# Expert tiles that add their rows to the result in memory, in place of scratch rows that are summed at the end

## The chip, the cores and the metric

One core of one Trainium2 chip runs the kernel. The metric is device time in microseconds (us), the median of the runs. Before the change it is 645.72 us (three runs, 644.44 to 645.94).

## What is computed

64 graphs of 128 nodes with 128 features go through one attention layer with an adjacency mask, and then every node (8192 tokens) through a mixture of 16 experts, of which it takes two:

```python
x = x + gnn(layernorm(x), adj, ...)            # 8 heads of 16, per graph; masked softmax; Wo
# experts, on layernorm(x)
probs = softmax(x @ gate_w + gate_b)
top_probs, top_idx = top_k(probs, 2)            # two experts per token
dispatch = sum(one_hot(top_idx) * top_probs / sum(top_probs))
hidden = silu(x @ w1[e]) * (x @ w2[e])          # 128 -> 256, for each expert e
expert_out = hidden @ w3[e]                     # 256 -> 128
x = x + sum_e(expert_out[e] * dispatch[e])
```

So each row of the result is the row after attention (called x2 here, kept in `x_all`) plus two weighted expert rows.

## The kernel before

**Attention, steps -5 to 64.** `run_steps` runs one software pipeline over the 64 graphs on all engines. Graph g's x2 is finished by VectorE at step g + 2 (L751, semaphore `x2_done`). GpSimd then scatters the normalised rows of each graph, with their gate and their destination index in two more columns, into regions of a memory tensor `slots` (`xs`), one region per expert, by two indirect DMAs per graph (L437, `scatter_graph`). On the side GpSimd splits the expert weights in two parts.

**Lists.** A tile is 128 rows of one region, so of one expert. There are 144 tiles (`NT`). The first 88 (`NT1`) are listed when 52 graphs (`SNAP`) have been scattered, in the order of the experts; the rest are listed when all graphs are, again from expert 0 on. `list_done` on VectorE writes each tile's weight column (`w_at`) and its first row (`row_at`, L653). Tiles behind the last real one read a block of fill rows, whose index lies beyond the bound of the scatter, so that nothing is written.

**Tiles.** `run_tiles` runs a second pipeline. SyncE loads tile t into one of 16 buffers `tile_in` (`load_tile`, L338 and L339: wait, load of the row number from SBUF into a register, DMA). TensorE transposes it (L1018, two steps ahead), does three products with w1 and w2 (L1211, L1213, L1216), a transpose (L1235) and the product with w3 (L1224), ScalarE weighs it with the gate into `tile_out` (L982, in the trace "probs", whose memory it uses), and GpSimd scatters the 128 rows to the scratch tensor `expert_rows` (`ys`) by an indirect DMA (`scatter_tile`, L474), each to a place of its own, so that no two scatters touch the same row. The load of tile t + 16, and ScalarE's write of tile t + 16, wait for the landing of tile t's scatter (`tile_scattered`). The order on GpSimd is written by hand: tile 0, then the two DMAs of graph 59, tiles 1 to 5, and after each of tiles 5, 6, 7 and 8 (`LIST_A` on) the two DMAs of one of the last four graphs, then tiles 9 and on, with a loop from tile 16. SyncE, between its loads of tiles 63 and 64, writes 16 blocks of fill rows behind the regions (L353) and waits for them and for the second list.

**End.** SyncE waits until all scatters have landed (L364), loads the scratch rows in 16 chunks of 512 KB (L368, L372), VectorE adds the two rows of each token (L880) and adds the sum to x2 (L883), and SyncE stores the chunk to `out` (L373).

Of the kernel before, what the change touches and what calls it, by code (L numbers as in the profile page):

```python
# [19 lines left out]
I32 = mybir.dt.int32  # L20
# [21 lines left out]
def graph_attention_moe(nc, x, adj, wq, bq, wk, bk, wv, bv, wo, bo, gate_w, gate_b, w1, w2, w3, out):  # L42
# [15 lines left out]
    CHUNK = 4  # L58
    PAIRS = 8


    LAG = 4
    TILE_LOOP = RING + LAG
# [26 lines left out]
    ONE_BANK = 12  # L90
    LOADED_FIRST = 4 * RING
    assert NT1 > LOADED_FIRST and SNAP_STEP >= T_LOOP_END and LIST_COLUMN + 2 * NT1 <= 512 and LIST_D < ONE_BANK < TILE_LOOP

# [9 lines left out]
    xs = nc.dram_tensor("slots", (E * REGION + P, ROW), F32, kind="Internal").ap()  # L103
    ys = nc.dram_tensor("expert_rows", (TOPK * TOKENS, D), F32, kind="Internal").ap()

    with ExitStack() as ctx:
        def sb(name, shape, dt=F32):
            return ctx.enter_context(nc.sbuf_tensor(name, shape, dt))

        def sem(name):  # L110
            return ctx.enter_context(nc.semaphore(name))
# [5 lines left out]
        with ExitStack() as first_use:  # L117
# [56 lines left out]
        expert_f, row_f = sb("expert_f", [1, NT]), sb("row_f", [1, NT])  # L174
        w_at, row_at = (sb(n, [1, NT], I32) for n in ("w_at", "row_at"))
        fill = sb("fill", [P, ROW])

# [7 lines left out]
        tile_out = probs[:, :, :, :].rearrange("p b h n -> p (b h) n")  # L185

        pair_rows = w12_sb[:, 0:PAIRS * CHUNK * TOPK * D].rearrange("p (r g d) -> p r g d", r=PAIRS, g=CHUNK)
        pair_sum = sb("pair_sum", [P, 2, CHUNK, D])

# [13 lines left out]
            "left_a", "left_b", "taken_done", "behind_done", "behind_rows", "begun_done",  # L203
            "passed_done", "table_psum", "table_f", "table_done", "regions_filled",
            "w12_hi_done", "w12_lo_done", "tile_T_psum", "tile_T_hi_done", "tile_T_lo_done", "gemm1_psum", "silu_done",
            "hidden_done", "hT_psum", "hT_done",
            "gemm2_psum", "tile_out_done", "pair_added", "sum_done", "out_stored", "apart",
# [3 lines left out]
        tile_scattered = [sem(f"tile_scattered{u}") for u in range(RING)]  # L211
        pair_loaded = [sem(f"pair_loaded{u}") for u in range(PAIRS)]

# [54 lines left out]
        def routed(t, k):  # L268

            if k % QUAD or (static(t) and t < 8):  # L270
                return None
            return (k // QUAD) % 2, quad_count(t, 8)

        def one_bank(n):
# [28 lines left out]
        def _(sp):  # L303
# [31 lines left out]
            def load_tile(t, u, first_lap):  # L335
                if not first_lap:
                    wait_apart(sp, tile_scattered[u], t - u)
                row = sp.value_load(row_at[0:1, bass.ds(t, 1)], min_val=0, max_val=FILL_ROW)  # L338
                sp.dma_start(tile_in[:, u, :], xs[bass.ds(row, P), :]).then_inc(tile_loaded[u], 16)  # L339


            for u in range(LAP):
# [19 lines left out]

            for u in range(RING):
                sp.wait_ge(tile_scattered[u], 16 * (NT // RING))  # L364
            ys_v = ys[0:TOPK * TOKENS, :].rearrange("(c p g k) d -> c p g (k d)", g=CHUNK, p=P, k=TOPK)
            out_v = out.rearrange("(c g) n d -> c n g d", g=CHUNK)
            for c in range(min(PAIRS, NCHUNK)):
                sp.dma_start(pair_rows[:, c % PAIRS], ys_v[c]).then_inc(pair_loaded[c % PAIRS], 16)  # L368
            for c in range(NCHUNK):
                sp.wait_ge(s["sum_done"], c + 1)  # L370
                if c + PAIRS < NCHUNK:
                    sp.dma_start(pair_rows[:, c % PAIRS], ys_v[c + PAIRS]).then_inc(pair_loaded[c % PAIRS], 16)  # L372
                sp.dma_start(out_v[c], xa[:, c * CHUNK:(c + 1) * CHUNK, :]).then_inc(s["out_stored"], 16)  # L373
            sp.wait_ge(s["out_stored"], 16 * NCHUNK)

        @block.gpsimd
        def _(pool):
# [16 lines left out]
            g_.iota(tile_row0[:, :], [[P, NT]], base=0, channel_multiplier=0, allow_small_or_imprecise_dtypes=True)  # L394
            g_.iota(dest[:, :, :], [[TOPK, QUAD], [1, TOPK]], base=0, channel_multiplier=TOPK * QUAD,
                    allow_small_or_imprecise_dtypes=True).then_inc(s["const_zeroed"], 1)
# [8 lines left out]

            g_.iota(fill[:, D + 1:D + 2].bitcast(I32), [[1, 1]], base=TOPK * TOKENS, channel_multiplier=1)
            g_.tensor_scalar(region_base[:, :], region_base[:, :], float(P), None, ALU.mult)
# [7 lines left out]
            def fill_rows(quads, made, at):  # L415

                ring = slice(QUAD * at, QUAD * at + QUAD)
                wait_apart(pool, s["gates_done"], made)
                wait_apart(pool, s["dest_done"], quads)
                g_.tensor_copy(rows[:, ring, :, D], gates[:, at, :, :])  # L420
                g_.tensor_copy(rows[:, ring, :, D + 1].bitcast(I32), dest[:, :, :]).then_inc(s["rows_made"], 1)
                wait_apart(pool, s["rows_made"], made)
                g_.tensor_scalar(dest[:, :, :], dest[:, :, :], float(QUAD * P * TOPK), None, ALU.add
                                 ).then_inc(s["dest_done"], 1)
# [81 lines left out]
        @block.vector  # L506
        def _(dve):
# [135 lines left out]
            def list_done(n):  # L643

                at = slice(0, NT1) if n == 1 else slice(NT1, NT)
                nt = at.stop - at.start
                dve.wait_ge(s["table_psum"], n)
                v.tensor_scalar(expert_f[:, at], qk_bank[0:1, LIST_COLUMN:LIST_COLUMN + nt], float(E - 1), None, ALU.min)
                v.tensor_tensor(row_f[:, at], qk_bank[0:1, LIST_COLUMN + nt:LIST_COLUMN + 2 * nt], tile_row0[:, 0:nt], ALU.add
                                ).then_inc(s["table_f"], 1)  # L650
                dve.wait_ge(s["table_f"], n)
                v.tensor_scalar(w_at[:, at], expert_f[:, at], float(DOWN), None, ALU.mult).then_inc(s["table_done"], 1)
                v.tensor_scalar(row_at[:, at], row_f[:, at], float(FILL_ROW), None, ALU.min).then_inc(s["table_done"], 1)  # L653

            def split_tile(g, b):
# [220 lines left out]

            for c in range(NCHUNK):
                xc = x_all[:, c * CHUNK * D:(c + 1) * CHUNK * D].rearrange("p (g d) -> p g d", d=D)
                dve.wait_ge(pair_loaded[c % PAIRS], 16 * (c // PAIRS + 1))
                v.tensor_tensor(pair_sum[:, c % 2], pair_rows[:, c % PAIRS, :, 0:D], pair_rows[:, c % PAIRS, :, D:2 * D],  # L880
                                ALU.add).then_inc(s["pair_added"], 1)
                dve.wait_ge(s["pair_added"], c + 1)
                v.tensor_tensor(xc, xc, pair_sum[:, c % 2], ALU.add).then_inc(s["sum_done"], 1)  # L883

        @block.scalar
        def _(act):
# [80 lines left out]
            def tile_step(t, k):  # L967
# [9 lines left out]
                if not static(g) or 0 <= g < NT:  # L977
                    u = (k - 3) % RING
                    act.wait_ge(s["gemm2_psum"], g + 1)
                    if not static(g) or g >= RING:  # L980
                        act.wait_ge(tile_scattered[u], g - u)
                    a.activation(tile_out[:, u, :], bank[4 if one_bank(g) else 4 + (k + 1) % 2][:, 0:D], ACT.Copy,  # L982
                                 scale=tile_in[:, u, D:D + 1]).then_inc(s["tile_out_done"], 1)
# [289 lines left out]
```

## Time and profile before

| | |
|---|---|
| median of three runs | 645.72 us |
| the profiled execution, its own time | 647.71 us |
| its span in the trace | 645.9 us |
| attention and routing, until the first result scatter | 0 to 380 us |
| tiles, first to last result scatter landed | 380 to 610.3 us |
| closing reads, sums and stores | 610.3 to 645.9 us |
| TensorE busy | 575.0 us (89%) |
| GpSimd busy | 409.9 us (63%) |

PE is TensorE's matmul, PEld its weight loads, DVE VectorE, ACT ScalarE, POOL GpSimd and SP SyncE; a "q" behind a name (POOLq, SPq) is the engine's sequencer, which hands instructions to the engine. L474 is line 474 of the kernel. Times are us from the start of the span. DMAs are shown from their issue to their landing. In a chain, "issue" is time in which the engine waited for nothing that the profile shows.

### The profile page before, as it was taken

What the parts mean: (1) busy time and instruction counts of PE and PEld (TensorE: products, weight loads), DVE (VectorE), ACT (ScalarE), POOL (GpSimd) and SP (SyncE); (2) the same over time, 40 slices, a digit from 0 to 9 for tenths busy, and PEclk for the clock granted to TensorE, in tenths of its full rate; (3) what the DMA queues carried; (4) which work ended last, traced back from release to release, by engine and by line L of the source; (5) the groups of instructions that cost most, each with busy time, mean ns of one, the idle gap of its engine ahead of it and who ended that gap; (6) DMA issues with size and microseconds to landing.
All of it is one profiled execution on the core that took longest, in us unless ns stands there. A gap on an engine that the chain in (4) does not pass through costs nothing.

```text
span 645.9 us, 21063 instructions
## 1 busy us (share of the span) xinstructions
PE 575.0 (89%) x4692; PEld 493.4 (76%) x4693; DVE 498.6 (77%) x1858; ACT 448.0 (69%) x1922; POOL 409.9 (63%) x587
## 2 busy tenths in 40 slices
PE   3999999999999999999999789999989999999400
PEld 3787888887887888878888578889878898898400
DVE  4789999998998999989999757566646666666284
ACT  1998999998998988989898625556545565565200
POOL 4223878787777776877787676777646666657500
PEclk9999999999999999999999969999989999999855
DMA  6994000000000000000002212333433332222199
GB/s 188 289 333 131 28 27 27 27 31 24 25 25 27 25 26 26 25 27 21 29 26 52 64 46 68 88 101 103 115 90 94 91 87 77 79 69 72 53 390 344
DMA packets 55832, 56.02 MB, mean 87 GB/s; under 512 B 8623, under 2 KB 45239, under 8 KB 55760
## 3 DMA queue, kind: packets, MB, share of 16 engines
q1 hardware_dynamic: 47056, 38.34, 20.7%
q0 software_dynamic: 8704, 16.93, 7.9%
q14 instruction: 53, 0.43, 0.2%
q8 instruction: 19, 0.31, 0.2%
HBM read 33.00 MB, written 23.28 MB: 87 GB/s over the span
## 4 chain that ended last, share of the span: by engine, by line
PE 71%; DMA 7%; issue 7%; SPq 6%; DVE 4%; ACT 3%; POOL 1%; POOLq 0%; ACTq 0%; DVEq 0%
PE bank L1068 15%; PE bank L1076 8%; PE bank L1224 7%; PE bank L1089 5%; PE bank L1211 4%; PE bank L1213 4%; PE bank L1061 4%; PE bank L1216 4%; DMA w_sb<-expert_rows 4%; PE bank L1235 4%; PE bank L1160 3%; PE bank L1183 2%; SPq L338 2%; PE bank L1123 2%; PE bank L1018 2%
## 5 line engine op out<-in xcount | busy, mean ns | idle before, releaser
L908 ACT ACTIVATE probs<-bank,neg_max 128x128 f32<-128x128 f32 x512 | 182.5, 376 | 13.5 <-DVE neg_max L696 11.9
L474 POOL DMA_INDIRECT expert_rows<-probs,tile_in x144 | 140.2, 974 | 76.0 <-issue 52.3
L437 POOL DMA_INDIRECT slots<-rows,slot x128 | 131.3, 1026 | 38.4 <-issue 38.4
L1068 PE MATMUL bank<-k_parity,q_pairs 128*128 128x256 f32 x512 | 134.0, 384 | 0.0
L836 DVE TENSOR_TENSOR q_pairs<-q_pairs,bank 128x256 f32<-128x256 f32 x144 | 60.6, 421 | 79.0 <-ACT q_pairs L975 78.6
L975 ACT ACTIVATE q_pairs<-bank 128x256 f32<-128x256 f32 x144 | 55.4, 385 | 89.1 <-PE bank L1216 88.6
L908 ACT ACTIVATION_READ_ACCUMULATOR probs<-bank,neg_max 128x1 f32 x512 | 109.2, 213 | 0.0
L447 POOL TENSOR_TENSOR rstd<-var_eps,neg_half 128x2 f32<-128x2 f32 x71 | 53.4, 752 | 70.8 <-DVE var_eps L818 70.4
L1224 PEld LDWEIGHTS bank<-w_sb,probsT 128*128 128x128 f32 x576 | 87.7, 193 | 12.5 <-issue 0.2
L1068 PEld LDWEIGHTS bank<-k_parity,q_pairs 128*128 128x128 f32 x512 | 88.0, 192 | 7.2 <-issue 0.2
L1224 PE MATMUL bank<-w_sb,probsT 128*128 x576 | 88.8, 277 | 0.0
L696 DVE TENSOR_REDUCE neg_max<-bank 128x4 f32<-128x512 f32 x128 | 87.4, 683 | 1.2 <-PE bank L1068 1.2
L917 ACT COPY probsT<-bank 128x512 f32<-128x512 f32 x128 | 78.3, 612 | 6.9 <-PE bank L1076 6.4
L1211 PE MATMUL bank<-w_hi,tile_T_hi 128*128 x144 | 70.5, 490 | 8.2 <-ACT tile_T_hi L893 7.1
L1076 PE MATMUL bank<-ident,probs 128*128 128x128 f32 x512 | 77.1, 273 | 0.4 <-ACT probs L908 0.2
L1076 PEld LDWEIGHTS bank<-ident,probs 128*128 128x128 f32 x512 | 63.1, 141 | 13.7 <-ACT probs L908 2.9
L843 DVE COPY probsT<-bank 128x256 f32<-128x256 f32 x144 | 61.1, 424 | 6.9 <-PE bank L1235 6.8
L982 ACT ACTIVATE probs<-bank,tile_in 128x128 f32<-128x128 f32 x144 | 52.9, 368 | 10.8 <-PE bank L1224 2.5
L1213 PE MATMUL bank<-w_lo,tile_T_hi 128*128 x144 | 58.1, 403 | 0.0
L1216 PE MATMUL bank<-w_hi,tile_T_lo 128*128 x144 | 57.5, 400 | 0.0
L1235 PE MATMUL bank<-ident,q_pairs 128*128 128x128 f32 x288 | 56.3, 278 | 0.0
L712 DVE SCALAR_TENSOR_TENSOR q_pairs<-bank,bqkv,pair_of 128x512 f32<-128x512 f32 x64 | 47.7, 746 | 2.9 <-PE bank L1171 1.5
(147 smaller groups left out, 1230.5 us busy)
## 6 DMA issues: line engine op xcount, KB each, us to landing
tile_in<-slots SPq DMA_DIRECT2D x144, 65.0 KB, 1.9
w_sb<-expert_rows SPq DMA_DIRECT2D x16, 512.0 KB, 8.1
w_sb<-in_L_ffn_w SPq DMA_DIRECT2D x2, 2048.0 KB, 18.7
out<-x_all SPq DMA_DIRECT2D x16, 256.0 KB, 7.2
expert_rows<-probs,tile_in POOLq DMA_INDIRECT x144, 2.3
slots<-rows,slot POOLq DMA_INDIRECT x128, 2.4
slots<-fill SPq DMA_DIRECT2D x17, 65.0 KB
x_all<-in_x SPq DMA_DIRECT2D x1, 512.0 KB, 4.3
```

Source lines behind the costliest of these rows:

```text
L437: g_.indirect_dma_start(out=xs, out_offset=bass.IndirectOffsetOnAxis(ap=slot[:, at, u, c:c + 1], axis=0), in_=rows[:, ring, c, :], in_offs ...
L474: g_.indirect_dma_start(out=ys, out_offset=bass.IndirectOffsetOnAxis(ap=tile_in[:, u, D + 1:D + 2].bitcast(I32), axis=0), in_=tile_out[:, ...
L696: v.tensor_reduce(neg_max[:, k % 2, 4 * h:4 * h + 4], score_bank[2 * (k % 2) + h][:, :].rearrange("p (a n) -> p a n", a=4), AX.X, ALU.max, ...
L908: ex = a.activation(probs[:, k % 2, head, :], score_bank[2 * (k % 2) + h][:, i * P:(i + 1) * P], ACT.Exp, bias=neg_max[:, k % 2, head:head ...
L917: a.copy(probsT[:, 4 * h:4 * h + 4, :], score_bank[2 * ((k + 1) % 2) + h][:, :].rearrange("p (h n) -> p h n", h=4)).then_inc(s["pt1_done" ...
L1068: last = mm(at[:, 2 * j * P:2 * (j + 1) * P], q_pairs[:, k % 2, 2 * h + j, :], k_parity[:, k % 2, :, :].rearrange("p a n -> p (a n)"), sta ...
L1076: last = tr(score_bank[2 * ((k + 1) % 2) + h][:, i * P:(i + 1) * P], probs[:, (k + 1) % 2, 4 * h + i, :], ident[:, :])
L1211: mm(bank[b][:, :], tile_T_hi[:, b, :], w12_hi[:, bass.ds(2 * col, UP)], start=True, stop=False)
L1213: mm(bank[b][:, :], tile_T_hi[:, b, :], w12_lo[:, bass.ds(2 * col, UP)], start=False, stop=False)
L1216: mm(bank[b][:, :], tile_T_lo[:, b, :], w12_hi[:, bass.ds(2 * col, UP)], start=False, stop=True).then_inc(s["gemm1_psum"], 1)
L1224: last = mm(bank[4 if one_bank(g) else 4 + b][:, 0:D], hiddenT[:, b, c * P:(c + 1) * P], w3_sb[:, bass.ds(col + c * D, D)], start=(c == 0) ...
L1235: last = tr(bank[2 if one_bank(g) else 2 + b][:, c * P:(c + 1) * P], hidden[:, b, c * P:(c + 1) * P], ident[:, :])
```

## The change

The scratch tensor, its 16 reads and the sums go away. Each chunk of x2 is stored to `out` as soon as its four graphs are done. A tile's scatter then goes to `out` itself, by token number, and adds (`compute_op=ALU.add`). A token occurs once within an expert and once in each of two experts, so tiles of one expert may be in flight together and tiles of different experts may not: the first tile of an expert waits until all earlier scatters have landed, any other tile only for the fourth before it (`FLIGHT`). The wait's count comes from a table `landed_at` that VectorE writes with the lists and that GpSimd reads into a register for each tile from tile 7 on; tiles 1 to 6 each wait for the one before.

```diff
-    ys = nc.dram_tensor("expert_rows", (TOPK * TOKENS, D), F32, kind="Internal").ap()
+    out_rows = out.rearrange("g n d -> (g n) d")
...
+        def landed_count(t, k):
+            return 16 * (t // FLIGHT + 1) if static(t) else (t - k % FLIGHT + FLIGHT) * (16 // FLIGHT)
...
             def load_tile(t, u, first_lap):
                 if not first_lap:
-                    wait_apart(sp, tile_scattered[u], t - u)
+                    wait_apart(sp, tile_landed[u % FLIGHT], landed_count(t - RING, u))
...
+            def store_chunk(c):
+                sp.wait_ge(s["x2_done"], (c + 1) * CHUNK)
+                sp.dma_start(out_v[c], xa[:, c * CHUNK:(c + 1) * CHUNK, :]).then_inc(s["out_stored"], 16)
+            for c in range(SNAP // CHUNK):
+                store_chunk(c)
...
-            for t in range(LOADED_FIRST):
-                load_tile(t, t % RING, t < RING)
+            for t in range(RING):
+                load_tile(t, t, True)
+            for c in range(SNAP // CHUNK, NCHUNK):
+                store_chunk(c)
+            for t in range(RING, LOADED_FIRST):
+                load_tile(t, t % RING, False)
...
-            for c in range(min(PAIRS, NCHUNK)):
-                sp.dma_start(pair_rows[:, c % PAIRS], ys_v[c]).then_inc(pair_loaded[c % PAIRS], 16)
-            for c in range(NCHUNK):
-                sp.wait_ge(s["sum_done"], c + 1)
-                if c + PAIRS < NCHUNK:
-                    sp.dma_start(pair_rows[:, c % PAIRS], ys_v[c + PAIRS]).then_inc(pair_loaded[c % PAIRS], 16)
-                sp.dma_start(out_v[c], xa[:, c * CHUNK:(c + 1) * CHUNK, :]).then_inc(s["out_stored"], 16)
+            for j in range(FLIGHT):
+                sp.wait_ge(tile_landed[j], 16 * (NT // FLIGHT))
             sp.wait_ge(s["out_stored"], 16 * NCHUNK)
...
             def scatter_tile(t, u):
                 wait_apart(pool, s["tile_out_done"], t + 1)
+                wait_apart(pool, tile_landed[u % FLIGHT], landed_count(t - FLIGHT, u))
+                if static(t) and t < 2 * FLIGHT - 1:
+                    for j in range(1, min(FLIGHT, t + 1)):
+                        pool.wait_ge(tile_landed[(t - j) % FLIGHT], landed_count(t - j, u - j))
+                else:
+                    behind = pool.value_load(landed_at[0:1, bass.ds(t, 1)], min_val=0, max_val=16 * (NT // FLIGHT))
+                    ahead = pool.snap(behind + 16, min_val=16, max_val=16 * (NT // FLIGHT)) if u % FLIGHT else None
+                    for j in range(1, FLIGHT):
+                        wait_apart(pool, tile_landed[(u - j) % FLIGHT], ahead if u % FLIGHT >= j else behind)
                 g_.indirect_dma_start(
-                    out=ys, out_offset=bass.IndirectOffsetOnAxis(ap=tile_in[:, u, D + 1:D + 2].bitcast(I32), axis=0),
+                    out=out_rows, out_offset=bass.IndirectOffsetOnAxis(ap=tile_in[:, u, D + 1:D + 2].bitcast(I32), axis=0),
                     in_=tile_out[:, u, :], in_offset=None,
-                    bounds_check=TOPK * TOKENS - 1, oob_is_err=False).then_inc(tile_scattered[u], 16)
+                    bounds_check=TOKENS - 1, oob_is_err=False, compute_op=ALU.add).then_inc(tile_landed[u % FLIGHT], 16)
...
+            pool.wait_ge(s["out_stored"], 16 * (SNAP // CHUNK))
+            pool.wait_ge(s["landed_done"], 1)
             scatter_tile(0, 0)
...
+            pool.wait_ge(s["out_stored"], 16 * NCHUNK)
+            pool.wait_ge(s["landed_done"], 2)
             with pool.Fori(RING, NT - RING + 1, RING) as t:
...
             def list_done(n):
+                v.tensor_tensor(first_f[:, lo:hi], expert_f[:, lo:hi], expert_f[:, lo - 1:hi - 1], ALU.not_equal
+                                ).then_inc(s["first_done"], 1)
+                dve.wait_ge(s["first_done"], n)
+                v.scalar_tensor_tensor(landed_at[:, lo:hi], first_f[:, lo:hi], 16.0, landed_all[:, lo:hi], ALU.mult, ALU.add
+                                       ).then_inc(s["landed_done"], 1)
...
-            for c in range(NCHUNK):
-                dve.wait_ge(pair_loaded[c % PAIRS], 16 * (c // PAIRS + 1))
-                v.tensor_tensor(pair_sum[:, c % 2], pair_rows[:, c % PAIRS, :, 0:D], pair_rows[:, c % PAIRS, :, D:2 * D],
-                                ALU.add).then_inc(s["pair_added"], 1)
-                dve.wait_ge(s["pair_added"], c + 1)
-                v.tensor_tensor(xc, xc, pair_sum[:, c % 2], ALU.add).then_inc(s["sum_done"], 1)
```

The destination index is now the token number (`dest` and the fill rows), a constant table `landed_all` is made at the start, and ScalarE's wait before it writes `tile_out` again goes to `tile_landed` as SyncE's does.

## Rows read from the trace of the kernel before

**Rows 1.** Page: busy time of the engines; tenths of the DMA queues by slice.
```profile
PE 575.0 (89%) x4692; PEld 493.4 (76%) x4693; DVE 498.6 (77%) x1858; ACT 448.0 (69%) x1922; POOL 409.9 (63%) x587
...
DMA  6994000000000000000002212333433332222199
```

**Rows 2.** Last stretch: busy (count) of PE, PEld, DVE, ACT, POOL; clock, DMA, GB/s.
```profile
612.00:646.00 34.00, 0.00 (x0) 0.00 (x0) 21.50 (x32) 0.00 (x0) 0.00 (x0) 0.50 1.03 367
```

**Rows 3.** Chain that ended last, at its end: start us, us, what.
```profile
605.89 0.03 POOLq L474
...
608.17 2.14 DMA expert_rows<-probs,tile_in
...
610.33 0.03 SPq L364
```

**Rows 4.** GpSimd in order of time, from the first result scatter.
```profile
379.96 1.14 POOL L474 DMA_INDIRECT expert_rows<-probs,tile_in  x1 [0.97 <-ACT probs L982]
...
383.96 0.97 POOL L474 DMA_INDIRECT expert_rows<-probs,tile_in  x1 [0.30 <-issue]
...
391.49 0.97 POOL L474 DMA_INDIRECT expert_rows<-probs,tile_in  x1 [1.21 <-ACT probs L982]
...
396.43 0.97 POOL L474 DMA_INDIRECT expert_rows<-probs,tile_in  x1 [0.30 <-issue]
...
398.98 0.97 POOL L437 DMA_INDIRECT slots<-rows,slot  x1 [0.30 <-issue]
400.26 0.97 POOL L474 DMA_INDIRECT expert_rows<-probs,tile_in  x1 [0.30 <-ACT probs L982]
```

**Rows 5.** Chain, 405 to 420 us: start us, us, what.
```profile
410.49 2.56 DMA expert_rows<-probs,tile_in
...
414.08 3.14 DMA tile_in<-slots
...
417.26 0.33 PE bank L1018
```

**Rows 6.** Page: a DMA queue; DMA issues with KB each, us to landing.
```profile
q0 software_dynamic: 8704, 16.93, 7.9%
...
tile_in<-slots SPq DMA_DIRECT2D x144, 65.0 KB, 1.9
...
out<-x_all SPq DMA_DIRECT2D x16, 256.0 KB, 7.2
expert_rows<-probs,tile_in POOLq DMA_INDIRECT x144, 2.3
```

**Rows 7.** Chain, 431 to 432 us: SyncE's sequencer on one tile load.
```profile
431.27 0.02 SPq L219
...
431.33 0.27 SPq L338
...
431.64 0.15 SPq L338
...
431.86 0.04 issue
```

**Rows 8.** Chain, 427 to 500 us: SyncE at the second list; w3 products behind it.
```profile
461.22 0.35 SPq L339
...
474.96 1.87 DMA tile_in<-slots
...
488.46 0.45 PE bank L1224 x4
...
498.68 0.45 PE bank L1224 x4
```

**Rows 9.** Stretches around a pause of TensorE, columns as in Rows 2.
```profile
472.00:476.80 4.80, 2.46 (x17) 2.06 (x15) 1.91 (x6) 1.75 (x6) 3.20 (x4) 1.00 0.18 55
476.80:481.20 4.40, 4.32 (x17) 3.67 (x18) 1.66 (x5) 1.17 (x4) 0.29 (x1) 0.61 0.24 63
```

**Rows 10.** VectorE in order of time: the last graph's result before the tiles.
```profile
368.04 0.28 DVE L751 TENSOR_TENSOR x_all<-bank,x_all 128x128 f32<-128x128 f32 x1
```

More of the change, by code:

```diff
@@ L58, in graph_attention_moe @@
     CHUNK = 4
-    PAIRS = 8
-    LAG = 4
+    LAG, FLIGHT = 4, 4
     TILE_LOOP = RING + LAG
@@ L91, in graph_attention_moe @@
     LOADED_FIRST = 4 * RING
+    assert SNAP % CHUNK == 0 and RING % FLIGHT == 0 and NT % RING == 0
     assert NT1 > LOADED_FIRST and SNAP_STEP >= T_LOOP_END and LIST_COLUMN + 2 * NT1 <= 512 and LIST_D < ONE_BANK < TILE_LOOP
@@ L175, in graph_attention_moe @@
         w_at, row_at = (sb(n, [1, NT], I32) for n in ("w_at", "row_at"))
+        first_f, landed_all = sb("first_f", [1, NT]), sb("landed_all", [1, NT])
+        landed_at = sb("landed_at", [1, NT], I32)
         fill = sb("fill", [P, ROW])
@@ L203, in graph_attention_moe @@
             "left_a", "left_b", "taken_done", "behind_done", "behind_rows", "begun_done",
-            "passed_done", "table_psum", "table_f", "table_done", "regions_filled",
+            "passed_done", "table_psum", "table_f", "table_done", "first_done", "landed_done", "regions_filled",
             "w12_hi_done", "w12_lo_done", "tile_T_psum", "tile_T_hi_done", "tile_T_lo_done", "gemm1_psum", "silu_done",
             "hidden_done", "hT_psum", "hT_done",
-            "gemm2_psum", "tile_out_done", "pair_added", "sum_done", "out_stored", "apart",
+            "gemm2_psum", "tile_out_done", "out_stored", "apart",
         )}
@@ L210, in graph_attention_moe @@
         tile_loaded = [sem(f"tile_loaded{u}") for u in range(RING)]
-        tile_scattered = [sem(f"tile_scattered{u}") for u in range(RING)]
-        pair_loaded = [sem(f"pair_loaded{u}") for u in range(PAIRS)]
+        tile_landed = [sem(f"tile_landed{j}") for j in range(FLIGHT)]
         def wait_apart(eng, semaphore, count):
@@ L336, in load_tile @@
                 if not first_lap:
-                    wait_apart(sp, tile_scattered[u], t - u)
+                    wait_apart(sp, tile_landed[u % FLIGHT], landed_count(t - RING, u))
                 row = sp.value_load(row_at[0:1, bass.ds(t, 1)], min_val=0, max_val=FILL_ROW)
                 sp.dma_start(tile_in[:, u, :], xs[bass.ds(row, P), :]).then_inc(tile_loaded[u], 16)
+            out_v = out.rearrange("(c g) n d -> c n g d", g=CHUNK)
+            def store_chunk(c):
[3 more added lines that the diff above has]
+                store_chunk(c)
             for u in range(LAP):
@@ L360, in _ @@
                     load_tile(t + k, k, False)
[L363 to L366, printed above, removed]
-            for c in range(min(PAIRS, NCHUNK)):
-                sp.dma_start(pair_rows[:, c % PAIRS], ys_v[c]).then_inc(pair_loaded[c % PAIRS], 16)
-            for c in range(NCHUNK):
-                sp.wait_ge(s["sum_done"], c + 1)
-                if c + PAIRS < NCHUNK:
-                    sp.dma_start(pair_rows[:, c % PAIRS], ys_v[c + PAIRS]).then_inc(pair_loaded[c % PAIRS], 16)
-                sp.dma_start(out_v[c], xa[:, c * CHUNK:(c + 1) * CHUNK, :]).then_inc(s["out_stored"], 16)
+            for j in range(FLIGHT):
+                sp.wait_ge(tile_landed[j], 16 * (NT // FLIGHT))
             sp.wait_ge(s["out_stored"], 16 * NCHUNK)
@@ L394, in _ @@
             g_.iota(tile_row0[:, :], [[P, NT]], base=0, channel_multiplier=0, allow_small_or_imprecise_dtypes=True)
-            g_.iota(dest[:, :, :], [[TOPK, QUAD], [1, TOPK]], base=0, channel_multiplier=TOPK * QUAD,
+            g_.iota(landed_all[:, :], [[16, NT // FLIGHT], [0, FLIGHT]], base=-16, channel_multiplier=0,
+                    allow_small_or_imprecise_dtypes=True)
+            g_.iota(dest[:, :, :], [[P, QUAD], [0, TOPK]], base=0, channel_multiplier=1,
                     allow_small_or_imprecise_dtypes=True).then_inc(s["const_zeroed"], 1)
@@ L404, in _ @@
                              pattern=[[1, E]], channel_multiplier=-1)
-            g_.iota(fill[:, D + 1:D + 2].bitcast(I32), [[1, 1]], base=TOPK * TOKENS, channel_multiplier=1)
+            g_.iota(fill[:, D + 1:D + 2].bitcast(I32), [[1, 1]], base=TOKENS, channel_multiplier=1)
             g_.tensor_scalar(region_base[:, :], region_base[:, :], float(P), None, ALU.mult)
@@ L422, in fill_rows @@
                 wait_apart(pool, s["rows_made"], made)
-                g_.tensor_scalar(dest[:, :, :], dest[:, :, :], float(QUAD * P * TOPK), None, ALU.add
+                g_.tensor_scalar(dest[:, :, :], dest[:, :, :], float(QUAD * P), None, ALU.add
                                  ).then_inc(s["dest_done"], 1)
@@ L653, in list_done @@
                 v.tensor_scalar(row_at[:, at], row_f[:, at], float(FILL_ROW), None, ALU.min).then_inc(s["table_done"], 1)
+                lo, hi = max(at.start, 1), at.stop
+                v.tensor_tensor(first_f[:, lo:hi], expert_f[:, lo:hi], expert_f[:, lo - 1:hi - 1], ALU.not_equal
[3 more added lines that the diff above has]
+                                       ).then_inc(s["landed_done"], 1)
             def split_tile(g, b):
@@ L980, in tile_step @@
                     if not static(g) or g >= RING:
-                        act.wait_ge(tile_scattered[u], g - u)
+                        act.wait_ge(tile_landed[u % FLIGHT], landed_count(g - RING, u))
                     a.activation(tile_out[:, u, :], bank[4 if one_bank(g) else 4 + (k + 1) % 2][:, 0:D], ACT.Copy,
```

3 lines of the change are left out of this document (removed).

## The prediction

> **What bounds the kernel now.** I read the page first: TensorE is busy 89% of the span and GpSimd 63% [rows 1], but these are means over three stages, so I took the stages one by one. Attention lasts to 380 us; the change hardly enters it. In the tiles TensorE sets the pace: the chain holds one w3 product per tile, and from the one at 488.46 to the one seven tiles later at 498.68 it takes 10.22 us, 1.46 us a tile [rows 8]. The last stretch has no matmul and 367 GB/s: reads, sums and stores [rows 2]. The chain's end shows where it begins: the last result scatter is issued at 608.17, lands 2.14 us later, SyncE sees it at 610.33, and all behind it, to 645.9, is the closing pass [rows 3]. That is 35.6 us.
>
> Then GpSimd in order of time. When it has a backlog it issues an indirect DMA every 1.28 us: 0.97 busy and 0.30 between [rows 4]. From a tile's scatter at 396.43 over two slot scatters, the second with no wait ahead of it, to 398.98, and to the next tile's at 400.26, which asks for `tile_out`, the steps are the same 1.28. The sequencer runs ahead: it passes the last move of L474 at 605.89, 2.3 us before that DMA starts [rows 3]. So a tile costs GpSimd 1.28 of TensorE's 1.46 us, a spare of only 0.18. It is already late once: the scatter of tile 11 (410.49) lands after 2.56, its buffer's next load is issued at 414.08 and lands at 417.22, and TensorE's transpose stands right behind it [rows 5]. The buffers allow TensorE some 6 tiles of lead over a late GpSimd, and no more.
>
> **The change, part by part.**
>
> *Closing pass:* removed, -35.6 us. What remains is the landing of the last scatter and about 1 us of waits.
>
> *Stores of x2:* 16 chunks of 256 KB, 7.2 us each to landing in the busy closing pass [rows 6]. They now lie in attention, where the 16 queues are nearly idle (0 tenths, [rows 1]). The last graph's x2 is ready at 368.3 [rows 10]; 7.2 later, at 375.5, all is stored, before the first scatter at 379.96 [rows 4] and long before tile 16, behind which it is asked for. On SyncE the first 13 stand ahead of the tile loads, which wait for graph 52's scatters anyway; the last three stand ahead of the load of tile 16, which waits for the scatter of tile 0 in any case. Cost: nothing; if that cover failed, at most one 7.2.
>
> *Lists:* two small VectorE operations per list, on one partition. An operation of 128 columns takes 0.28 [rows 10]; two of them: +0.5 us once. The second list is made behind tile 8, with 80 tiles to go: nothing.
>
> *Sequencer of GpSimd, per tile:* added are a register load, four more waits each with an increment, and the arithmetic for two counts. SyncE does the same kind of work: from 431.33 to 431.90 the load (0.27), its arithmetic (0.15) and its assertion take 0.57 with their gaps, an increment 0.06 [rows 7]. I count 0.57 for the load, 4 x 0.1 for waits and increments, 0.26 for the sum with 16 and its assertion, 0.15 for the other count, and 0.13 that is there today: 1.5 us. The sequencer works beside the engine [rows 3], so the interval c is the larger of this and the engine's. From below: 1.28, if the sequencer is quicker than I think. From above: the accumulate needs a second source address for each row. If this adds half to the descriptor work, 0.97 becomes 1.46 and c is 1.46 + 0.30 = 1.76. I take c = 1.5.
>
> *Landing L of an accumulating scatter:* today 2.3 us [rows 6]. It must now read the row of `out` before it writes. No row shows that. From below 0 added (a gain has no reason: the same bytes are written), from above a whole tile load from memory, 1.9 us [rows 6], ahead of the write: L between 2.3 and 4.2. I take the middle, 3.2.
>
> The Trainium skill weighs this differently: "Collectives: The Full Stack" (The bandwidth ceiling: the fold count and why AG ≠ RS ≠ AR) says that a reducing transfer is slower because it emits two source descriptors per chunk, not because of the add. If only the queues' work doubles, 0.2 us is added, as software DMAs take 7.9% of 16 engines for 8704 packets, 94 ns each and 32 to a scatter [rows 6]: by the rule L would be 2.5 and the sum below 22 us lower. No row here shows which.
>
> *Ordering waits:* who is first? From the reference's inputs I counted the rows of each expert (2878 for the largest, 179 for the smallest), at 52 graphs and at the end, and built both lists: 138 real tiles and 6 fill tiles, and 29 that are the first of an expert: tiles 4, 9, and 27 more from 27 to 136. Such a tile starts L + 0.3 after the one before instead of c. Queued behind the waiting instruction are all later scatters and, up to tile 8, the slot scatters of the last graphs; who waits are the loads sixteen tiles on, and so TensorE.
>
> *The sum,* from the first scatter on, taking GpSimd as the bound. Tile 1 starts at 383.96 as now [rows 4]. Tiles 2 to 5 each wait for the one before: 4 x (L + 0.3) = 14.0, 397.96. Tile 6 comes 4.94 later, as 396.43 comes after 391.49, for the gates and two slot scatters lie between; tiles 7, 8 and 9 follow at 3 x 3.83 = 11.5 (396.43 to 400.26 is one such step), their landing waits being covered by the two slot scatters in each: 414.4. Then 134 tiles x c = 201.0 and 27 firsts x (L + 0.3 - c) = 27 x 2.0 = 54.0: 669.4. Last landing 3.2, end 1, lists 0.5: 674.1.
>
> One more pause: SyncE's last load of the old list is at 461.22, the next lands in 13.74 + 1.87 us [rows 8]. GpSimd's backlog of some 13 tiles covers it but for the refill of the pipeline, about 1 us (today, with no backlog, some 4.4). Sum: 675 us of span. Written out, 411 + 107c + 32L plus the pause. It is made against the span, 645.9; the profiled execution's own time is 647.71, 1.8 over it, and the median 645.72, 0.2 below it. So I take the sum as the time: 675.
>
> TensorE needs 134 x 1.46 = 196 in the same stretch; it is 59 us short of GpSimd's 255, so GpSimd is the bound, whatever TensorE does. I assume that the clock stays.
>
> **The rivals.**
>
> *Faster: the add is nearly free.* Both unknowns at their lower end, c = 1.28 and L = 2.3: 411 + 137 + 73.6 and the pause of 4.4 give 626 us, 20 faster. For it: the sequencer's lead [rows 3], and that the bytes of a scatter are few. Against: even then the 27 firsts cost 1.32 each, 36 us, which eats the closing pass. The point: with c = 1.28 the change breaks even at L = 2.95, with c = 1.5 at L = 2.3, today's value. Chance 0.15, and 0.04 for a result within 0.3% on the way there (0.3% is about what a measurement of this kernel can tell from no change).
>
> *GpSimd writes more descriptors.* c = 1.76 with L = 3.2: 411 + 188 + 102 + 1 = 702. For it: 0.97 us is spent on 128 rows today, so a share of it must grow with descriptors; against it: the tile's row adds no new index. Beside it stands the Trainium skill, "DMA: Bandwidth & Descriptors" (SWDGE vs HWDGE vs iDMA), by which software on GpSimd computes one pair of descriptors, a read and a write, for each DMA operation. No row here shows what a second read adds. Chance 0.20.
>
> *The register load does not run ahead.* If GpSimd must be idle for it, the 0.57 and what follows stand between two DMAs: c = 1.28 + 0.57 + 0.26 = 2.1, sum 411 + 225 + 102 + 1 = 739 us. Against: the sequencer's lead; but no GpSimd load is in the trace. Chance 0.08.
>
> *The clock falls.* From 472.00 to 476.80 TensorE was idle for 4.80 - 2.46 = 2.3 us; in the next 4.4 us the granted clock was 0.61, so mostly at the lower of its two levels (1.2 GHz) [rows 9]. A first tile makes it pause about as long. At 1.2 GHz a tile takes twice the 1.46 us, more than GpSimd's mean of 1.9. If half of the time went so, the mean is 2.2 a tile, 134 x 0.3 = 40 more: 715. Against: for an ordinary tile TensorE would pause only 0.4 us (1.9 - 1.46), and GpSimd's tiles in hand would cover a short slow stretch. Chance 0.05.
>
> *The waits do not do what they say:* were a boundary's wait ended by counts that are always reached, the 54 us fall away: 675 - 54 = 621. The counts in the diff are right as I work them out for both halves of a group of four; 0.02.
>
> **How the numbers follow.** The forecast, GpSimd as bound at c from 1.4 to 1.6 and L from 2.6 to 3.8, reaches from 645 to 705, with 0.46. Slower 0.79 (forecast, descriptors, load, clock), within 0.3% 0.04, faster 0.17. The range leaves out the outermost tenth of either side: 630 to 716.
>
> **What would show it.** The intervals of the result scatters on GpSimd in the loop: 1.28 (sequencer free), 1.5 (sequencer) or 1.76 with a longer busy time (descriptors). The landing of the result scatters in the DMA issues: 3.2. In the waits, GpSimd waiting on its own scatters some 29 times for about 2 us each; TensorE idle on tile loads all along. The granted clock by stretch. The end: no chain behind the last landing. The prediction is wrong if L stays below 2.6 with c at 1.3, or if c is near 2.

## The result and the profile after

The changed kernel takes 742.64 us (median of four runs, 742.09 to 744.12) against 645.08 beside it: 1.152 times the time before, 95% interval 1.150 to 1.155. I had forecast 675 with a range of 630 to 716. The direction was right, the size was not. Of the four executions of `plain_free_apart` below, one took 735.06 us at a granted clock of 0.752 where the other three had 0.984 to 0.987, so its median is that of the three.

From the page of the changed kernel (span; busy times; granted clock by slice; the software DMA queue; the costliest group; two DMA issues):

```profile
span 740.4 us, 22257 instructions
...
PE 620.3 (84%) x4692; PEld 517.6 (70%) x4693; DVE 483.7 (65%) x1830; ACT 453.2 (61%) x1922; POOL 493.1 (67%) x589
...
PEclk9999999999999999999979899997998988788995
...
q0 software_dynamic: 24832, 16.94, 16.7%
...
L500 POOL DMA_INDIRECT out<-probs,tile_in x144 | 223.7, 1553 | 121.7 <-issue 84.3
...
tile_in<-slots SPq DMA_DIRECT2D x144, 65.0 KB, 1.8
...
out<-probs,tile_in POOLq DMA_INDIRECT x144, 3.3
```

The result scatter is now L500. Its busy time on GpSimd is 1553 ns where it was 970 [rows 4], and its landing 3.3 us where it was 2.3 [rows 6]. The software queue moves the same bytes as before in 24832 packets, not 8704. The 128 slot scatters are unchanged at 32 packets each, 4096; the rest is 144 packets for each adding scatter where a plain one has 32. The last landing is the end of the span; the closing pass is gone as meant.

Stretches of the changed kernel, columns as in Rows 2:

```profile
0.00:380.00 380.00, 360.85 (x3261) 301.91 (x3263) 336.91 (x1385) 318.86 (x1502) 259.33 (x433) 0.98 0.26 76
...
420.00:460.00 40.00, 33.28 (x190) 28.14 (x190) 18.86 (x56) 17.61 (x56) 31.28 (x21) 0.91 0.51 66
460.00:500.00 40.00, 31.37 (x184) 25.20 (x183) 18.99 (x55) 17.57 (x56) 29.20 (x20) 1.00 0.48 62
500.00:540.00 40.00, 27.61 (x164) 24.53 (x162) 15.84 (x48) 14.65 (x48) 25.75 (x17) 0.83 0.57 82
```

Attention is as long as before: the first result scatter starts at 379.41 (379.96 before). From 420 to 540 us TensorE is busy 28 to 33 of 40 us.

GpSimd in order of time, the first tiles and the start of the steady part:

```profile
383.97 1.56 POOL L500 DMA_INDIRECT out<-probs,tile_in  x1 [0.30 <-issue]
388.17 1.54 POOL L500 DMA_INDIRECT out<-probs,tile_in  x1 [2.64 <-ACT probs L1010]
392.27 1.53 POOL L500 DMA_INDIRECT out<-probs,tile_in  x1 [2.55 <-ACT probs L1010]
...
419.22 1.58 POOL L500 DMA_INDIRECT out<-probs,tile_in  x1 [0.30 <-issue]
421.10 1.57 POOL L500 DMA_INDIRECT out<-probs,tile_in  x1 [0.31 <-issue]
422.98 1.55 POOL L500 DMA_INDIRECT out<-probs,tile_in  x1 [0.30 <-issue]
```

Tiles 1 to 5 follow each other in 4.0 to 4.2 us; tile 9 starts at 419.22. From there an ordinary tile takes 1.86 us: 1.55 busy and the same 0.30 between as before. And at the first tile of an expert:

```profile
556.60 1.55 POOL L500 DMA_INDIRECT out<-probs,tile_in  x1 [0.30 <-ACT probs L1010]
558.45 1.55 POOL L500 DMA_INDIRECT out<-probs,tile_in  x1 [0.30 <-issue]
562.82 1.55 POOL L500 DMA_INDIRECT out<-probs,tile_in  x1 [2.82 <-issue]
564.68 1.55 POOL L500 DMA_INDIRECT out<-probs,tile_in  x1 [0.30 <-issue]
```

From 558.45 to 562.82 is 4.37 us. The chain shows what lies in it, and in the second part the sequencer's round for an ordinary tile:

```profile
558.45 3.33 DMA out<-probs,tile_in
...
561.81 0.02 POOLq L221
...
562.08 0.03 POOLq L500
562.11 0.49 issue
...
562.82 0.07 POOL out L500
...
565.56 0.03 POOLq L500
565.59 0.49 issue
...
566.47 0.30 POOLq L496
...
567.31 0.03 POOLq L500
```

The scatter lands 3.33 us after its start. The sequencer sees it at 561.81, steps through the three waits, and hands the next scatter over at 562.08; the engine starts it at 562.82. So 1.04 us lie between landing and start, where I had 0.3. Below, the hand-over rows of two tiles in a row, 565.56 and 567.31, are 1.75 us apart: the sequencer's own work for one tile, with the load of the count (0.30) and a gap of 0.49 behind each hand-over. It is shorter than the engine's 1.86.

Of the time from the start of tile 9's scatter (419.22) to that of the last (736.34), 317.1 us, the 27 first tiles behind tile 9 take 116.3 (4.31 each) and the other 107 take 200.8 (1.88 each). That is nearly all of the answer; what remained was to find out what each of the two numbers is made of.

### The profile page after: what moved, and what is told of

Read it like the earlier page. It is cut to its first block, busy times and chain, and to the rows that moved or that the text cites. A ratio compares the mean times of both kernels' runs of the same rounds, so it can differ in the third digit from the quotient of the medians.

```text
span 740.4 us, 22257 instructions
## 1 busy us (share of the span) xinstructions
PE 620.3 (84%) x4692; PEld 517.6 (70%) x4693; DVE 483.7 (65%) x1830; ACT 453.2 (61%) x1922; POOL 493.1 (67%) x589
## 3 DMA queue, kind: packets, MB, share of 16 engines
q0 software_dynamic: 24832, 16.94, 16.7%
## 4 chain that ended last, share of the span: by engine, by line
PE 45%; issue 20%; DMA 17%; POOLq 8%; DVE 4%; POOL 3%; ACT 2%; SPq 1%; ACTq 0%; DVEq 0%
DMA out<-probs,tile_in 15%; PE bank L1096 13%; PE bank L1104 7%; POOLq L496 5%; PE bank L1117 4%; PE bank L1089 3%; PE bank L1188 2%; PE bank L1211 2%; PE bank L1151 2%; POOL out L500 2%; PE bank L1199 2%; PE bank L1198 2%; PE bank L1252 2%; ACT probs L936 1%; POOLq L221 1%
## 5 line engine op out<-in xcount | busy, mean ns | idle before, releaser
L500 POOL DMA_INDIRECT out<-probs,tile_in x144 | 223.7, 1553 | 121.7 <-issue 84.3
L1252 PEld LDWEIGHTS bank<-w_sb,probsT 128*128 128x128 f32 x576 | 96.2, 210 | 14.9 <-issue 0.2
L1046 PE MATMUL bank<-ident,tile_in 128*128 128x128 f32 x144 | 46.8, 326 | 66.0 <-DMA tile_in<-slots 62.2
L1252 PE MATMUL bank<-w_sb,probsT 128*128 x576 | 96.4, 294 | 0.0
L1239 PE MATMUL bank<-w_hi,tile_T_hi 128*128 x144 | 76.8, 533 | 13.6 <-issue 11.6
L1046 PEld LDWEIGHTS bank<-ident,tile_in 128*128 128x128 f32 x144 | 22.1, 154 | 80.0 <-DMA tile_in<-slots 74.2
L921 ACT CAST tile_T_hi<-bank 128x128 fp32r<-128x128 f32 x144 | 37.7, 262 | 62.0 <-PE bank L1046 61.1
L1244 PE MATMUL bank<-w_hi,tile_T_lo 128*128 x144 | 62.3, 432 | 0.0
```

The source lines that it names most:

```text
L500: g_.indirect_dma_start(out=out_rows, out_offset=bass.IndirectOffsetOnAxis(ap=tile_in[:, u, D + 1:D + 2].bitcast(I32), axis=0), in_=tile_o ...
L1046: tr(in_bank(g, b)[:, 0:P], tile_in[:, u, 0:D], ident[:, :]).then_inc(s["tile_T_psum"], 1)
L1239: mm(bank[b][:, :], tile_T_hi[:, b, :], w12_hi[:, bass.ds(2 * col, UP)], start=True, stop=False)
L1244: mm(bank[b][:, :], tile_T_lo[:, b, :], w12_hi[:, bass.ds(2 * col, UP)], start=False, stop=True).then_inc(s["gemm1_psum"], 1)
L1252: last = mm(bank[4 if one_bank(g) else 4 + b][:, 0:D], hiddenT[:, b, c * P:(c + 1) * P], w3_sb[:, bass.ds(col + c * D, D)], start=(c == 0) ...
```

## The experiments

The theory after the result, called "both" in the expectations: an adding scatter costs GpSimd's engine 1.55 us, and close behind it the sequencer needs 1.74; and each first tile costs landing plus 1.04. The rival: the engine alone counts, and the sequencer's work hides in its lead.

Several kernels below scatter to 16384 rows of their own ("apart"), which needs no order. They leave the sum of a token's two rows out of the result, and tiles 1 to 6 do not wait for each other. The main lines of their common edit:

```diff
-    out_rows = out.rearrange("g n d -> (g n) d")
+    ys = nc.dram_tensor("expert_rows", (TOPK * TOKENS, D), F32, kind="Internal").ap()
+    out_rows = ys
...
+                for k in range(TOPK):
+                    sp.dma_start(ys_v[c, k], xa[:, c * CHUNK:(c + 1) * CHUNK, :]).then_inc(s["out_stored"], 16)
...
-            g_.iota(dest[:, :, :], [[P, QUAD], [0, TOPK]], base=0, channel_multiplier=1,
+            g_.iota(dest[:, :, :], [[TOPK, QUAD], [1, TOPK]], base=0, channel_multiplier=TOPK * QUAD,
```

Each chunk of x2 is now stored three times in place of once, and the first scatter of these kernels starts 3 to 9 us later than the 379.4 of the changed kernel. That the stores are the cause was not tested; it has to be kept in mind when spans are compared.

### Plain scatters with all the ordering (`plain_ordered`)

```diff
-                    bounds_check=TOKENS - 1, oob_is_err=False, compute_op=ALU.add).then_inc(tile_landed[u % FLIGHT], 16)
+                    bounds_check=TOKENS - 1, oob_is_err=False).then_inc(tile_landed[u % FLIGHT], 16)
```

> The changed kernel with a plain scatter to the result in place of the adding one; all ordering waits and the table stay. The rows overwrite x2, so the sums are left out of the result. Theory 'both': the adding scatter keeps GpSimd's engine busy 1.55 us, and close behind it stands its sequencer, whose own round for one tile (load of the count, five waits, dispatch) took 1.74 us in the trace of the change. Then the engine's time falls to 0.97, the interval in the loop to 1.74 and not to 1.28, and a first tile starts 3.35 us after the one before (2.3 landing, 1.04 from landing to start). S9 about 414; 134 x 1.74 = 233; 27 x 1.6 = 43; landing and end 4: span about 694. Rival 'engine alone': the sequencer's work is hidden by running ahead; interval 1.28, 414 + 172 + 27 x 2.07 = 56 + 4: about 645.

Measured: 702.38 us, span 699.4, ratio to the kernel before 1.091 (1.088 to 1.094). GpSimd in order of time:

```profile
486.78 0.97 POOL L500 DMA_INDIRECT out<-probs,tile_in  x1 [0.80 <-ACT probs L1010]
488.54 0.97 POOL L500 DMA_INDIRECT out<-probs,tile_in  x1 [0.79 <-ACT probs L1010]
490.29 0.97 POOL L500 DMA_INDIRECT out<-probs,tile_in  x1 [0.78 <-ACT probs L1010]
```

The engine is busy 0.97 us again, yet an ordinary tile takes 1.76: the gap has grown to 0.79. At a first tile the chain of this kernel reads:

```profile
546.27 2.24 DMA out<-probs,tile_in
...
548.83 0.51 issue
...
549.56 0.07 POOL out L500
```

2.24 of landing and 1.05 from there to the start. The 27 first tiles take 3.33 each, 89.9 in all, the other 107 tiles 194.7, tile 9 starts at 411.43. "Both" gave 694, the engine alone 645. So even an add that cost nothing would have left the kernel 9% slower than before: the ordering alone, waits and sequencer's work, costs more than the closing pass of 35.6 us.

### Adding scatters without order, sequencer's work kept (`add_table_apart`)

The common edit, and a table whose counts are always reached:

```diff
-                v.scalar_tensor_tensor(landed_at[:, lo:hi], first_f[:, lo:hi], 16.0, landed_all[:, lo:hi], ALU.mult, ALU.add
+                v.scalar_tensor_tensor(landed_at[:, lo:hi], first_f[:, lo:hi], 0.0, landed_all[:, lo:hi], ALU.mult, ALU.add
```

> Adding scatters as in the change, but to 16384 rows of their own, each set to x2 beforehand, so that no order is needed; the table gives counts that are always reached, and tiles 1 to 6 do not wait for each other. The work of the sequencer is the same as in the change; only the waiting for other experts is gone. The sum of a token's two rows is left out. Both theories: interval 1.86 throughout, tile 9 at about 413; 134 x 1.86 = 249, landing and end 5: span 667. If instead the span stays above 700, the boundaries are not what I think, and the landing or TensorE's clock holds the tiles.

Measured: 673.10 us, span 671.4, ratio 1.044 (1.041 to 1.047). Its first scatter starts at 385.66, 6.3 later than in the change. The 27 tiles that were first now take 50.7 us in place of 116.3, and from the first scatter to tile 9, where tiles 1 to 6 had waited for each other, it is 31.0 us in place of 39.8. Together the ordering waits cost 65.6 + 8.8 = 74.4 us.

### Plain scatters without order, sequencer's work kept (`plain_table_apart`)

The common edit, the table whose counts are always reached, and the plain scatter.

> As add_table_apart, with plain scatters: what is left of the change is the sequencer's work per tile, without adds and without order; the sum of a token's two rows is left out. 'Both': the sequencer's round of 1.74 us sets the interval; 408 + 134 x 1.74 = 233 + 4: span 645. 'Engine alone': TensorE's pace of 1.46 us as before, span 612.

Measured: 655.78 us (six runs, 655.06 to 659.66), ratio 1.018 (1.016 to 1.020). The profiled execution is one of the two longest, 659.65, with a span of 657.9. GpSimd:

```profile
484.69 0.97 POOL L501 DMA_INDIRECT expert_rows<-probs,tile_in  x1 [0.77 <-ACT probs L1011]
486.42 0.97 POOL L501 DMA_INDIRECT expert_rows<-probs,tile_in  x1 [0.76 <-ACT probs L1011]
488.24 0.97 POOL L501 DMA_INDIRECT expert_rows<-probs,tile_in  x1 [0.85 <-issue]
```

No add, no order that ever waits, and still 1.73 to 1.82 us a tile with 0.97 of them busy. The sequencer is the bound of this kernel; the run without the load below bears this out. Of the 13 us over my figure about half, 6.8, lies ahead of tile 9, which starts at 414.83 where I had 408, after a first scatter at 388.49; the other half is a mean interval of 1.79 us where I had 1.74.

### Plain scatters without order and without the table (`plain_free_apart`)

The common edit, the plain scatter, and in `scatter_tile` the whole block of `behind` and `ahead` taken out.

> Plain scatters to rows of their own, no table and no waits for other experts (only for the fourth tile before); x2 is stored during attention, and there is no closing pass, so the sum of a token's two rows is left out. This prices the closing pass alone: 645.9 - 35.6 + 1.5, a span of 612. If the stores of x2 were not hidden in attention it would be some us longer, up to 7.

Measured: 616.36 us, span 613.6, ratio 0.959 (0.955 to 0.962), with a first scatter at 384.75. The closing pass was worth what I took it for, even with three stores a chunk, and against the kernel above the sequencer's work is worth 657.9 - 613.6 = 44 us of span, less some 4 of later start. By the medians it is 39 us.

### The load of the count, or the waits? (`plain_waits_apart`)

Plain scatters, apart; the three waits stay, on counts worked out from the loop's register:

```diff
-                    behind = pool.value_load(landed_at[0:1, bass.ds(t, 1)], min_val=0, max_val=16 * (NT // FLIGHT))
-                    ahead = pool.snap(behind + 16, min_val=16, max_val=16 * (NT // FLIGHT)) if u % FLIGHT else None
...
                     for j in range(1, FLIGHT):
-                        wait_apart(pool, tile_landed[(u - j) % FLIGHT], ahead if u % FLIGHT >= j else behind)
+                        wait_apart(pool, tile_landed[(u - j) % FLIGHT], landed_count(t - j - FLIGHT, u - j))
```

> As plain_table_apart (plain scatters, rows of their own, the sum of a token's two rows left out), with the three waits per tile kept but on counts worked out from the loop's register: the load of the count, its assertion and the sum with 16 are gone. If the load is what makes the sequencer's round 1.76 us, it falls by 0.57 + 0.2 to about 1.0 to 1.2, below TensorE's 1.46: span 616, as plain_free_apart (613.6). If the waits are, it stays above 645.

Measured: 616.44 us, span 611.4, ratio 0.958 (0.955 to 0.961). The same as with no waits at all. The chain at its end shows the sequencer's round:

```profile
605.58 0.03 POOLq L497
...
606.63 0.03 POOLq L497
```

From hand-over to hand-over it is 1.05 us, where it was 1.75 with the load. So it takes the load and what hangs on it to lift the sequencer over TensorE's 1.46 us; the waits alone do not. The load without the three waits was not run. An estimate from these rounds, 1.75 less three waits of 0.1, puts it at 1.45, just at TensorE's pace.

### Adding scatters without order and without the table (`add_free_apart`)

As `plain_free_apart`, with the adding scatter.

> As add_table_apart (adding scatters to rows of their own, the sum of a token's two rows left out), and now also without the load of the count and the waits for other experts on GpSimd's sequencer; only the wait for the fourth tile before stays. If the engine's 1.55 + 0.30 us alone sets the interval, the sequencer's round of 1.76 us lies beside it and nothing changes: 672 as there. If the two add up in part (the load waits for the engine), it falls below 665.

Measured: 671.94 us, span 670.3, ratio 1.040 (1.037 to 1.044); with the table it was 673.10. Its group of result scatters:

```profile
L494 POOL DMA_INDIRECT expert_rows<-probs,tile_in x144 | 223.8, 1554 | 46.0 <-issue 31.4
```

Under an adding scatter the sequencer's work is hidden: its round of 1.75 us is 0.1 shorter than the engine's 1.86. The two do not add up: the load does run beside the engine.

### What the adding scatter's time is spent on

Adding scatters, apart, without the table, of 64 rows, of 32 rows, and of 128 rows with 64 columns; and plain ones of 64 rows:

```diff
-                    out=out_rows, out_offset=bass.IndirectOffsetOnAxis(ap=tile_in[:, u, D + 1:D + 2].bitcast(I32), axis=0),
-                    in_=tile_out[:, u, :], in_offset=None,
+                    out=out_rows, out_offset=bass.IndirectOffsetOnAxis(ap=tile_in[0:HALF, u, D + 1:D + 2].bitcast(I32), axis=0),
+                    in_=tile_out[0:HALF, u, :], in_offset=None,
```

> As add_free_apart, but each scatter takes the first 64 rows of its tile alone; the other rows are left out. If the engine's time is spent on each row's descriptors, its busy time falls from 1.55 by about half of what the rows cost: to between 0.8 and 1.1 us, and TensorE's pace returns: span 612 to 630. If it were a fixed price of the adding form, busy would stay near 1.5.

> As add_half_rows, with a plain scatter of 64 rows; the other rows are left out. Busy time for 128 rows is 0.97. With it the price of one row and the fixed part follow for both forms: theory per row: plain 0.6 to 0.75, and the adding one above it by 0.29 (half of 0.58). Theory fixed: 0.58 above it, as for 128 rows. Span 612.

> As add_free_apart, with rows of 64 columns in place of 128 (256 bytes); the other columns are left out. Theory per row: the engine's busy time stays 1.55 and the span at 672; the landing falls by little. Theory of bytes: busy falls toward 1.26 and the span below 640.

> As add_half_rows, with the first 32 rows of each tile; the others are left out. Busy time was 1.55 for 128 rows and 1.41 for 64, plain 0.97 and 0.91: mostly a fixed price. A straight line gives 1.34 for 32 rows. If 64 rows were on a step (work in groups of 64), it stays 1.41 or falls far below.

The group of the result scatter (busy, mean ns | idle) on the page of each. Adding, 64 rows:

```profile
L495 POOL DMA_INDIRECT expert_rows<-probs,tile_in x144 | 203.3, 1412 | 47.8 <-issue 33.0
```

Adding, 32 rows:

```profile
L495 POOL DMA_INDIRECT expert_rows<-probs,tile_in x144 | 189.4, 1316 | 49.0 <-issue 34.4
```

Adding, 128 rows of 64 columns:

```profile
L495 POOL DMA_INDIRECT expert_rows<-probs,tile_in x144 | 223.9, 1555 | 44.8 <-issue 35.5
```

Plain, 64 rows:

```profile
L495 POOL DMA_INDIRECT expert_rows<-probs,tile_in x144 | 130.6, 907 | 85.5 <-issue 65.2
```

Plain, 128 rows (the kernel without order and table above):

```profile
L494 POOL DMA_INDIRECT expert_rows<-probs,tile_in x144 | 139.9, 971 | 73.8 <-issue 50.3
```

My expectation for 64 adding rows missed: 1412 ns, not 800 to 1100, and a span of 652.2, not under 630. So did the one for 64 plain rows: 907 ns, not 600 to 750. After the first of these, 32 rows came near the straight line (1316 ns for 1340; span 638.8). Columns do not matter (1555 ns, span 668.8), and the plain scatter of 64 rows leaves TensorE the bound (614.3). Plain goes from 971 to 907 ns when 64 rows fall away, 1 ns a row, so some 840 are fixed. Adding goes from 1554 to 1412 (2.2 ns a row) and to 1316 (3 ns a row); carried on to no rows it leaves some 1220 to 1270. So, by this estimate, about 0.4 of the 0.58 us that the add costs GpSimd is a fixed price of the adding form and the rest comes with the rows. The packets do follow the rows: less the 4096 of the slot scatters, the software queue's 24832, 15616 and 11008 are 144, 80 and 48 for each adding scatter of 128, 64 and 32 rows, one a row and 16 more, while a plain one has 32 at 128 and at 64 rows.

### Every tile a first tile (`add_all_first`)

```diff
-                v.scalar_tensor_tensor(landed_at[:, lo:hi], first_f[:, lo:hi], 16.0, landed_all[:, lo:hi], ALU.mult, ALU.add
+                v.scalar_tensor_tensor(landed_at[:, lo:hi], one[0:1, 0:1].to_broadcast([1, hi - lo]), 16.0, landed_all[:, lo:hi], ALU.mult, ALU.add
```

> The changed kernel in which every tile from 7 on is taken for the first of an expert, so that every adding scatter waits for the one before. If a first tile costs landing (3.3) and 1.04 from there to the next start, 4.3 us in all, 134 tiles give 576 behind tile 9 at 419: span 999. If part of the 4.3 was the emptying of several tiles in flight or a TensorE pause, the interval is shorter: 3.6 and 906.

Measured: 1000.98 us, span 999.3. GpSimd in order of time:

```profile
701.86 1.55 POOL L500 DMA_INDIRECT out<-probs,tile_in  x1 [2.78 <-ACT probs L1010]
706.18 1.55 POOL L500 DMA_INDIRECT out<-probs,tile_in  x1 [2.77 <-issue]
710.55 1.55 POOL L500 DMA_INDIRECT out<-probs,tile_in  x1 [2.82 <-issue]
```

4.3 us for every tile. The price of a first tile is its own, whatever is in flight; and it holds at a granted clock of 0.82 over this span, the lowest of the profiled executions.

### The wait for the newest scatter last (`add_newest_last`)

```diff
-                    for j in range(1, FLIGHT):
+                    for j in range(FLIGHT - 1, 0, -1):
```

> The changed kernel with the order of three waits turned round: the sequencer asks first for the third tile before, last for the one just before, which lands last. Behind the last landing two waits and two increments fewer stand (0.10 us each in the trace of the change). Theory: 27 first tiles from tile 7 on start 0.2 us sooner, 5 us less: span 735. Rival: the time from landing to start is set by the dispatch alone; nothing, 740.

Measured: 736.94 us, span 736.3; ratio to the kernel before 1.143 (1.141 to 1.146), where the change has 1.152. The chain at a first tile:

```profile
557.37 3.33 DMA out<-probs,tile_in
...
560.84 0.49 issue
...
561.55 0.07 POOL out L500
```

3.33 of landing, and from 560.70 to 561.55 it is 0.85 in place of 1.04. A first tile takes 4.12 in place of 4.31, and 27 x 0.19 is 5.1; 4 to 6 us came. The rest of the wake-up is hand-over and start: 560.84 to 561.55.

## Why the prediction was wrong, step by step

*Bound:* right. GpSimd sets the pace behind its first scatter, and the trace has the 107 ordinary and 27 first tiles of the sum.

*Closing pass, stores, lists:* right. -35.6 us, nothing, and about nothing: the first scatter starts at 379.41, so the single stores are hidden, and plain_free_apart gives 613.6 where I had 612.

*The interval c of an ordinary tile, "I take c = 1.5":* the step that failed first, with the largest share: 107 tiles take 200.8 us and not 160.5, 40 us. Two terms were mis-sized in it. The engine's part is 1.55 + 0.30 = 1.86, above even my upper end of 1.76, since the adding form has a fixed price, by the estimate above some 0.4 us, that I had not thought of; I had only weighed descriptors by row, and the runs of 64 and 32 rows show that what comes with the rows is the smaller part. The rival "GpSimd writes more descriptors" (1.76, 702 us) had the right place and the wrong mechanism for most of it. The Trainium skill, "DMA: Bandwidth & Descriptors" (SWDGE vs HWDGE vs iDMA), has software on GpSimd compute a pair of descriptors for each DMA operation. No run here counts the pairs; the time that does grow with the rows is the smaller part, 2.2 to 3 ns a row where plain rows take 1.0.

And the sequencer's part, for which I counted 1.5, is 1.75. I left out the gap of 0.49 behind each hand-over, and the other terms together came 0.25 lower than I had them. The gap was in the trace of before, at the end of its chain:

```profile
605.21 0.03 POOLq L474
...
605.92 0.49 issue
```

From the hand-over at 605.21 to the next, at 605.89 [rows 3], it is 0.68 us, the whole round with one wait and no load. The sequencer is the bound with plain scatters (plain_ordered, plain_table_apart), and is 0.1 us short of it here.

*Landing L:* the number was right, 3.2 forecast and 3.3 measured, partly by luck. It was the middle between nothing and a whole tile load, for a read ahead of the write. But landing counts from the scatter's start, and 0.58 of the added 1.1 us (3.33 - 2.24) is as much as the engine's work ahead of it has grown. What the read itself costs was not separated. The Trainium skill's rule in "Collectives: The Full Stack" (The bandwidth ceiling: the fold count and why AG ≠ RS ≠ AR), that the second read costs and not the add, would have given 2.5 by the packets of before. The measurement decides: 144 packets for one scatter and not 64, and 1.0 us more to landing on the page.

*A first tile, "L + 0.3":* failed. The 0.3 was the gap between two scatters that are both in the engine's queue. A first tile's scatter is not in it: the sequencer holds it back, and behind the landing stand its waits, the hand-over and the start, 1.04 us (4.37 - 3.33). The trace of before shows the hand-over and start where GpSimd had no backlog, at tile 5, whose weighing by ScalarE was:

```profile
390.27 0.37 ACT L982 ACTIVATE probs<-bank,tile_in 128x128 f32<-128x128 f32 x1
```

It ends at 390.64 and the scatter that waited for it starts at 391.49 [rows 4]: 0.85 us, not 0.3, and the same as in add_newest_last. In the sum: 116.3 for 94.5, 22 us.

*Tile 9* started at 419.22 and not at 414.4, 5 us, by the same two terms. For what follows the last start, and the pause, the sum had 5.7 us and the trace 4.1; with this 1.6 less the four differences (40.3, 21.8, 4.8, -1.6) make the 65 us between 675 and 740.4.

*Rivals:* the load that does not run ahead (739 us) named nearly the measured time by the wrong cause: add_free_apart and add_table_apart differ by 1 us in 672, so the load is hidden here. The granted clock did fall, to 0.83 from 500 to 540 us, but it cost little: 107 ordinary tiles at 1.86 are 199.0 of their 200.8 us. The free add (626) is refuted from two sides, as plain_ordered is at 699.4 without any add. That the waits do nothing is refuted by the 74 us that they cost.

*Range:* both ends of c and L were asked for by rows, but the wake-up had no range at all, and the fixed price of a new form of an instruction lay outside of mine.

No version here beats the kernel before while it computes the result; add_newest_last, at 736.94, beats only the change. Scatters of two tiles in one instruction would share the fixed price; that was not tried, as two tiles of different experts may not be in one.

## What to carry to other kernels

An instruction that waits for a landing pays landing plus wake-up, and the wake-up (waits, hand-over, start) is to be read where the engine's queue is empty, never from the gaps in a backlog. Count the sequencer's round per tile from one hand-over to the next, gaps included: in plain_table_apart a register load from memory made the sequencer the bound while the engine was busy for 0.97 of some 1.75 us, 55%. And when a change turns an instruction into a costlier form of itself on an engine with 0.18 us to spare per tile, ask first what the form costs at no rows at all.

## What the runs showed of the hardware that was not expected

An adding indirect scatter of 128 rows keeps GpSimd busy 1.55 us (plain 0.97), of which some 1.25 (plain 0.84) is left when the line is carried on to no rows; at 64 columns it is 1555 ns. It goes out in 144 packets where a plain one has 32, and lands 3.3 us after its start, 1.0 later. GpSimd's sequencer takes 0.49 to 0.51 us behind a hand-over of an indirect DMA before its next instruction, and 1.04 us pass from a landing to the start of the scatter that waited for it, 0.85 with the newest wait last.
